# A fused transformer kernel on Trainium2: the down product of an expert pair runs two steps behind its up product's step instead of one

## The chip, the cores and the metric

The kernel runs on one core of one Trainium2 chip. The metric is the device time of one execution in microseconds (us). The core's engines each work through their own list of instructions in order and meet at semaphores: TensorE (PE in the profile, its weight loads PEld) multiplies matrices, VectorE (DVE) does elementwise work and reductions, ScalarE (ACT) does activation functions and copies, GpSimd (POOL) does elementwise work and gathers, SyncE (SP) issues DMAs.

## The reference, cut to what matters

The input is 16 sequences of 256 tokens, 128 features each (4096 tokens). Five layers follow one another, each with a layer norm and a residual: a mixture of experts that takes one of 8 experts for each token, causal softmax attention, the first mixture again, and then two kinds of layers that the change touches: a second mixture (here called the sparse mixture), a linear attention with decay, and the sparse mixture again with the same weights.

```python
x = x + 0.5 * L1_ffn(layernorm(x))      # sparse mixture, 32 experts, 6 of 40 logits count
x = x + L1_attn(layernorm(x))           # linear attention
x = x + 0.5 * L1_ffn(layernorm(x))      # sparse mixture again
# inside L1_ffn, for each expert e (W: gate, up 128 -> 64, down 64 -> 128):
y = silu(x @ Wg.T) * (x @ Wu.T) @ Wd.T
out = out + w[e][:, None] * y           # w is 0 for an expert that a token did not choose
```

All 32 experts are computed for all tokens; the routing weights are zero where a token did not choose the expert.

## The kernel before, in words

The first three layers run one after the other in stages of their own. The last three are written as one interleaved section (`f1_pe`, `f1_act`, `f1_dve`, `f1_pool`, `f1_sp`): the sparse mixture is computed in 16 passes (`PASSES`, lines 705 and 706), one for each of 8 chunks of 512 tokens in the first sparse layer and one in the second, and the linear attention of a chunk (`la_pe` and its companions) runs between the two passes of that chunk. A pass has 16 units (`U1`), one for each pair of experts, so there are 256 units; a unit works on a pair (128 hidden rows) and a chunk of 512 tokens.

The work of one unit u, across the engines:

- PE, `gates(u)`: three matmuls of 128x512 (weights and tokens split in a high and a low half of 16 bits), lines 1064 to 1066, into PSUM bank u % 2. It waits until ScalarE has emptied that bank (`f1_act`).
- PE, `ups(u)`: three more into bank 2 + u % 2. It waits until VectorE has emptied that bank (`f1_t2`).
- ScalarE, line 1123: silu of the gate bank into `gate`, a ring of three.
- VectorE, line 1191 (t1): the up bank times `gate`, in place in PSUM; line 1203 (t2): times the routing weights, into `t2`, a ring of two. t2 of unit u also waits for the subtraction of unit u-2.
- ScalarE, line 1129: the high half of `t2` into `h_hi`, a ring of four. ScalarE does it one step late, behind the silu of the next unit.
- GpSimd, line 1144: the low half, `t2 - h_hi`, into `h_lo`.
- PE, `down(u)`: three matmuls, lines 1087 to 1089, that add to bank ACC over the 16 units of a pass. It waits for the low half (`f1_lo`).

Every engine has a loop over steps u that writes this order out by hand. PE's step u is `gates(u + 2)`, `down(u - 1)`, `ups(u + 2)`, and then what routing (`pre_pe`) and the linear attention (`la_pe`) have at this step. At the end of a pass the sum goes back to tokens: ScalarE copies bank ACC into `yT` (line 1126) in its step 16q+2, PE transposes it in the same step (`by_token`, line 1097), and VectorE adds it to the residual in its step 16q+4 (`add`, line 1183).

Routing of the next pass is spread over the steps of the one before and the first 13 steps of its own (`pre_dve_a`, `pre_dve_b`, `pre_act`; o is the step counted from the pass's first unit). Of it the prediction speaks of three parts: ScalarE's exponential at o = 3 (line 883), for which the profile shows a table load ahead of it and another ahead of the silu behind it; VectorE's sum of the exponentials at o = 5 (line 801) with its reciprocal (line 847); and VectorE's scaling of the exponentials at o = 6 (line 804), which reads two operands from SBUF. In the first 16 steps GpSimd also gathers the remaining rows of the layer before (line 488).

Of the kernel before, what the change touches and what calls it, by code (L numbers as in the profile page):

```python
# [43 lines left out]
U1 = E1R // 2  # L44
# [18 lines left out]
def macaron(nc, t, out, stages):  # L63
    with ExitStack() as ctx:
# [5 lines left out]
        def S(name):  # L70
            if name not in sems:
                sems[name] = ctx.enter_context(nc.semaphore(name))
            return sems[name]
# [174 lines left out]
        def loaded(eng, *names):  # L248
            for n in names:
                eng.wait_ge(load_sem(n), 16 * (len(LOAD_GROUPS[group[n]]) if n in group else 1))  # L250

        def split_ready(eng, *names):
            eng.wait_ge(S("w_lo"), 1 + max(SPLIT_ORDER.index(n) for n in names))
# [65 lines left out]
        def link(v, ins):  # L319
            links[0] += 1  # L320
            ins.then_inc(S("dve_link"), 1)
            v.wait_ge(S("dve_link"), links[0])
# [45 lines left out]
        def cols(c, w=CW):  # L368
            return bass.ds(c * w, w)
# [337 lines left out]
        UNITS = len(PASSES) * U1  # L707
# [6 lines left out]
        def routing(u):  # L714

            p = u // U1 + 1
            return [(q, u - (q - 1) * U1) for q in (p, p + 1) if 0 <= q < len(PASSES)]

        def attending(u):
            return [(j, u - s) for j, s in enumerate(LA_STARTS) if 0 <= u - s <= 20]  # L720
# [149 lines left out]
        def pre_act(act, p, o):  # L870
            c = PASSES[p][0]
            if o in (-4, -3):
                act.wait_ge(S("f1_nmr"), p + 1)
                if p > 1:

                    act.wait_ge(S("p1_xT"), XH_DONE + p - 1)
                norm_act(act, xn[:, p % 2], c, 2 * (o + 4)).then_inc(S("p1_xn"), 1)
            elif o == -1:
                act.wait_ge(S("p1_xT"), XH_DONE + p + 1)
                act.activation(XH[:, cols(c)], PS[:, MISC, :], ACT.Copy).then_inc(S("p1_xh"), 1)  # L880
            elif o == 3:
                act.wait_ge(S("f1_shift"), p + 1)
                act.activation(ra, lg, ACT.Exp, scale=INV_A).then_inc(S("f1_exp"), 1)
            elif o == 12:
                act.wait_ge(S("f1_wT_ps"), p + 1)
                if p > 1:

                    act.wait_ge(S(f"f1_routed{p % 2}"), 16 * (p // 2))
                act.activation(wT[0:E1R, p % 2, :], PS[0:E1R, MISC, :], ACT.Copy).then_inc(S("f1_wT"), 1)
# [163 lines left out]


        H_BUF = 4
        TAIL = 5

        def f1_pe(pe):
            split_ready(pe, "wg", "wu", "wd", "cw")
            loaded(pe, "wq1", "wk1", "wv1", "wo1")  # L1060

            def project(u, nm, bank):
                w, tok = slice(u % U1 * P, (u % U1 + 1) * P), cols(PASSES[u // U1][0])
                pe.matmul(PS[:, bank, :], hi[nm][:, w], XH[:, tok], start=True, stop=False)  # L1064
                pe.matmul(PS[:, bank, :], hi[nm][:, w], XL[:, tok], start=False, stop=False)  # L1065
                return pe.matmul(PS[:, bank, :], lo[nm][:, w], XH[:, tok], start=False, stop=True)  # L1066

            def gates(u):
                if u >= 2:

                    pe.wait_ge(S("f1_act"), u - 1)
                project(u, "wg", u % 2).then_inc(S("f1_gate"), 1)

            def ups(u):
                if u >= 2:

                    pe.wait_ge(S("f1_t2"), u - 1)
                project(u, "wu", 2 + u % 2).then_inc(S("f1_up"), 1)

            def down(u):  # L1080
                k, j = u % U1, u % H_BUF
                if k == 0 and u:

                    pe.wait_ge(S("f1_yT"), u // U1)
                pe.wait_ge(S("f1_lo"), u + 1)
                w = slice(k * P, (k + 1) * P)
                pe.matmul(PS[:, ACC, :], hi["wd"][:, w], h_hi[:, j, :], start=k == 0, stop=False)  # L1087
                pe.matmul(PS[:, ACC, :], hi["wd"][:, w], h_lo[:, j, :], start=False, stop=False)  # L1088
                pe.matmul(PS[:, ACC, :], lo["wd"][:, w], h_hi[:, j, :], start=False, stop=k == U1 - 1).then_inc(S("f1_down"), 1)  # L1089

            def by_token(p):
                pe.wait_ge(S("f1_yT"), p + 1)
                if p + 2 < len(PASSES):

                    pe.wait_ge(S("f1_shift"), p + 3)
                for k in range(CHUNK_T):
                    ins = pe.transpose(PS[:, MISC, k * P:(k + 1) * P], yT[:, k * P:(k + 1) * P], ident[:, :])
                ins.then_inc(S("f1_y"), 1)

            for u in range(FIRST_UNIT, UNITS + TAIL):  # L1100
                if 0 <= u + 2 < UNITS:
                    gates(u + 2)
                if 1 <= u <= UNITS:
                    down(u - 1)
                if 0 <= u + 2 < UNITS:
                    ups(u + 2)
                if u > U1 and u % U1 == 2:
                    by_token(u // U1 - 1)
                for p, o in routing(u):
                    pre_pe(pe, p, o)  # L1110
                for j, r in attending(u):
                    la_pe(pe, j, r)

        def f1_act(act):
            loaded(act, "bq1")

            for u in range(FIRST_UNIT, UNITS + TAIL):
                if 0 <= u < UNITS:
                    act.wait_ge(S("f1_gate"), u + 1)
                    if u >= G_BUF:  # L1120

                        act.wait_ge(S("f1_t1"), u - G_BUF + 1)
                    act.activation(gate[:, u % G_BUF, :], PS[:, u % 2, :], ACT.Silu, scale=INV_A).then_inc(S("f1_act"), 1)  # L1123
                if u > U1 and u % U1 == 2:
                    act.wait_ge(S("f1_down"), u // U1 * U1)
                    act.activation(yT, PS[:, ACC, :], ACT.Copy).then_inc(S("f1_yT"), 1)
                if 1 <= u <= UNITS:
                    act.wait_ge(S("f1_t2"), u)
                    act.activation(h_hi[:, (u - 1) % H_BUF, :], t2[:, (u - 1) % 2, :], ACT.Copy).then_inc(S("f1_hi"), 1)  # L1129
                for p, o in routing(u):  # L1130
                    pre_act(act, p, o)
                for j, r in attending(u):
                    la_act(act, j, r)
# [40 lines left out]
        def f1_dve(v):  # L1174
            loaded(v, "eb", "bk1", "bv1", "bo1")
            v.wait_ge(S("la_Dm"), 1)
            link(v, v.tensor_scalar(plain["eb"][:, :], plain["eb"][:, :], H_SCALE, None, ALU.mult))

            def add(p):
                xc = X[:, chunk_tiles(PASSES[p][0]), :]  # L1180
                v.wait_ge(S("f1_xadded"), 2 * p + 2)
                v.wait_ge(S("f1_y"), p + 1)
                v.scalar_tensor_tensor(xc, PS[:, MISC, :].rearrange("p (k d) -> p k d", d=P), 0.5 * ROUTE_SCALE / (W_SCALE * H_SCALE), xc,
                                       ALU.mult, ALU.add).then_inc(S("f1_x"), 1)

            for u in range(FIRST_UNIT, UNITS + TAIL):
                b = u % 2
                if 0 <= u < UNITS:
                    v.wait_ge(S("f1_act"), u + 1)
                    v.wait_ge(S("f1_up"), u + 1)  # L1190
                    v.scalar_tensor_tensor(PS[:, 2 + b, :], PS[:, 2 + b, :], INV_A, gate[:, u % G_BUF, :], ALU.mult, ALU.mult)\  # L1191
                     .then_inc(S("f1_t1"), 1)
                for p, o in routing(u):
                    pre_dve_a(v, p, o)
                for j, r in attending(u):
                    la_dve_a(v, j, r)
                if 0 <= u < UNITS:
                    v.wait_ge(S("f1_t1"), u + 1)
                    v.wait_ge(S(f"f1_rows{u % W_BUF}"), 32 * (u // W_BUF + 1))
                    if u >= 2:  # L1200

                        v.wait_ge(S("f1_lo"), u - 1)
                    v.tensor_tensor(t2[:, b, :], PS[:, 2 + b, :], w_rows[:, u % W_BUF, :], ALU.mult).then_inc(S("f1_t2"), 1)  # L1203
                if u > U1 and u % U1 == 4:
                    add(u // U1 - 1)
                for p, o in routing(u):
                    pre_dve_b(v, p, o)
                for j, r in attending(u):
                    la_dve_b(v, j, r)
# [665 lines left out]
```

## Time and profile before

| what | us |
| --- | --- |
| median of 3 runs (lowest, highest) | 1422.25 (1419.78, 1423.93) |
| the profiled execution | 1421.14 |
| its span, first to last instruction | 1419.4 |
| interleaved section, first gate matmul to last down matmul | 784.7 to 1413.4 |
| TensorE busy over the span | 1155.6 (81%) |
| VectorE busy | 1015.5 (72%) |
| ScalarE busy | 735.4 (52%) |
| GpSimd busy | 680.7 (48%) |

How to read it: times in the trace count from the start of the span. The profile's matmuls overlap: one of 128x512 shows 0.38 us, but the next one starts 0.215 us later, so TensorE's idle time in the profile begins only when a modelled matmul has ended. "Idle before" names the engine whose semaphore ended the wait. The section's steady TensorE step (nine matmuls of 128x512) is visible in the trace's last stretch, where steps follow each other at 1.94 us.

### The profile page before, as it was taken

Reading aid. Unit: us, or ns where it says so; the run is one execution under the profiler, and the core shown is the slowest. Engines: PE = TensorE matmul, PEld = TensorE weight load, DVE = VectorE, ACT = ScalarE, POOL = GpSimd, SP = SyncE. Lnnn points to the kernel's source line nnn. Section 1 sums busy time; section 2 is a strip of 40 time slices with the busy share of each in tenths; the row PEclk is TensorE's granted clock in tenths of the full one; section 3 lists DMA queues with packets and bytes.
Section 4 is the critical chain, followed back from the end, with each engine's and each line's share of the span. In section 5 each row is a group of like instructions: output and inputs, shape, how many; then the busy total and the mean of one; then the engine's idle time right before and its main releaser. Section 6 shows DMA issues by size and latency. Waiting matters only on the chain.

```text
span 1419.4 us, 28036 instructions
## 1 busy us (share of the span) xinstructions
PE 1155.6 (81%) x9480; PEld 680.3 (48%) x9480; DVE 1015.5 (72%) x2461; ACT 735.4 (52%) x1221; POOL 680.7 (48%) x821
## 2 busy tenths in 40 slices
PE   1119995898999997417996889999999999999998
PEld 1117773466565664305775335454554444545443
DVE  5735554788888886554455778878878888888875
ACT  1223332354555554213333667777776676766664
POOL 4750141472333333472060786656655555565664
PEclk9999996898999997557999899999999999999999
DMA  7160110000000000024121533433333333433343
GB/s 240 37 217 24 33 53 15 15 18 1 2 1 0 0 0 2 6 72 139 31 54 31 127 118 107 115 102 102 116 111 109 106 105 107 115 112 114 128 133 100
DMA packets 90739, 107.15 MB, mean 75 GB/s; under 512 B 13806, under 2 KB 54512, under 8 KB 89980
## 3 DMA queue, kind: packets, MB, share of 16 engines
q1 hardware_dynamic: 86524, 97.19, 22.6%
q0 software_dynamic: 4096, 8.40, 2.1%
q8 instruction: 72, 1.18, 0.3%
q14 instruction: 47, 0.39, 0.1%
HBM read 88.76 MB, written 16.78 MB: 74 GB/s over the span
## 4 chain that ended last, share of the span: by engine, by line
PE 42%; DVE 19%; issue 19%; POOL 9%; ACT 7%; DMA 2%; SPq 2%; POOLq 0%; DVEq 0%; ACTq 0%
PE PS L1064 4%; POOL R L1642 4%; PE PS L1066 4%; PE PS L1065 4%; PE PS L587 3%; PE PS L575 3%; DVE PS L1191 3%; DVE R L1203 2%; PE PS L571 2%; PE PS L1087 2%; PE PS L1089 2%; PE PS L1088 2%; POOL R L1144 2%; PE PS L577 2%; PE PS L589 2%
## 5 line engine op out<-in xcount | busy, mean ns | idle before, releaser
L1144 POOL TENSOR_TENSOR R<-R 128x512 f16<-128x512 f32 x256 | 297.6, 1163 | 227.0 <-ACT R L1129 226.3
L1191 DVE SCALAR_TENSOR_TENSOR PS<-PS,R 128x512 f32<-128x512 f32 x256 | 177.1, 692 | 103.3 <-ACT R L1123 53.2
L1129 ACT ACTIVATE R<-R 128x512 f16<-128x512 f32 x256 | 160.6, 627 | 144.8 <-DVE R L1203 144.4
L1203 DVE TENSOR_TENSOR R<-PS,R 128x512 f32<-128x512 f32 x256 | 174.7, 683 | 5.6 <-POOL R L1144 2.1
L1123 ACT ACTIVATE R<-PS 128x512 f32<-128x512 f32 x256 | 150.7, 589 | 42.0 <-PE PS L1066 40.4
L488 POOL DMA_INDIRECT R<-sorted_y,pos x64 | 62.1, 970 | 159.1 <-DMA sorted_y<-R 144.9
L1457 ACT ACTIVATE R<-PS 128x768 f32<-128x768 f32 x128 | 103.6, 809 | 57.0 <-PE PS L1340 55.4
L642 ACT ACTIVATE R<-PS 128x512 f32<-128x512 f32 x96 | 57.3, 597 | 139.2 <-PE PS L577 127.7
L1087 PE MATMUL PS<-R,wd_hi 128*128 128x512 f16 x256 | 98.0, 383 | 29.9 <-POOL R L1144 28.8
L1639 POOL TENSOR_TENSOR carrier<-minus_half 128x1 f32<-128x1 f32 x128 | 25.2, 197 | 196.7 <-ACT R L1457 196.3
L679 DVE CAST R<-R 128x512 f16<-128x512 f32 x96 | 43.8, 456 | 105.1 <-PE PS L589 97.9
L1064 PE MATMUL PS<-XH,wu_hi 128*128 128x512 f16 x256 | 97.5, 381 | 3.4 <-DVE R L1203 3.1
L1064 PE MATMUL PS<-XH,wg_hi 128*128 128x512 f16 x256 | 97.7, 381 | 0.5 <-ACT R L1123 0.4
L1065 PE MATMUL PS<-XL,wg_hi 128*128 128x512 f16 x256 | 97.3, 380 | 0.0
L1065 PE MATMUL PS<-XL,wu_hi 128*128 128x512 f16 x256 | 97.3, 380 | 0.0
L1066 PE MATMUL PS<-XH,wu_lo 128*128 128x512 f16 x256 | 97.3, 380 | 0.0
L1089 PE MATMUL PS<-R,wd_lo 128*128 128x512 f16 x256 | 97.3, 380 | 0.0
L1088 PE MATMUL PS<-R,wd_hi 128*128 128x512 f16 x256 | 97.3, 380 | 0.0
L1066 PE MATMUL PS<-XH,wg_lo 128*128 128x512 f16 x256 | 97.3, 380 | 0.0
L480 POOL DMA_INDIRECT sorted_x<-R,pos x64 | 76.2, 1190 | 39.3 <-issue 39.3
L1530 DVE TENSOR_REDUCE R<-PS 128x2 f32<-128x512 f32 x128 | 87.0, 679 | 0.0
L587 PE MATMUL PS<-w_hi,R 128*128 x384 | 83.8, 226 | 0.2
(287 smaller groups left out, 3186.5 us busy)
## 6 DMA issues: line engine op xcount, KB each, us to landing
R<-routed SPq DMA_DIRECT2D x512, 128.0 KB, 3.0
R<-sorted_x SPq DMA_DIRECT2D x12, 512.0 KB, 6.6
sorted_y<-R SPq DMA_DIRECT2D x24, 256.0 KB, 2.3
R<-in_w SPq DMA_DIRECT2D x2, 2048.0 KB, 9.3
sorted_x<-zeros SPq DMA_DIRECT2D x12, 256.0 KB, 4.6
X<-in_x SPq DMA_DIRECT2D x4, 512.0 KB, 4.9
out<-X SPq DMA_DIRECT2D x8, 256.0 KB, 3.2
sorted_x<-R,pos POOLq DMA_INDIRECT x64, 2.2
```

What stands on the lines that cost most here:

```text
L587: pe.matmul(ps, h0_hi[:, k, h], w_hi, start=False, stop=False)
L1064: pe.matmul(PS[:, bank, :], hi[nm][:, w], XH[:, tok], start=True, stop=False)
L1065: pe.matmul(PS[:, bank, :], hi[nm][:, w], XL[:, tok], start=False, stop=False)
L1066: return pe.matmul(PS[:, bank, :], lo[nm][:, w], XH[:, tok], start=False, stop=True)
L1087: pe.matmul(PS[:, ACC, :], hi["wd"][:, w], h_hi[:, j, :], start=k == 0, stop=False)
L1088: pe.matmul(PS[:, ACC, :], hi["wd"][:, w], h_lo[:, j, :], start=False, stop=False)
L1089: pe.matmul(PS[:, ACC, :], lo["wd"][:, w], h_hi[:, j, :], start=False, stop=k == U1 - 1).then_inc(S("f1_down"), 1)
L1123: act.activation(gate[:, u % G_BUF, :], PS[:, u % 2, :], ACT.Silu, scale=INV_A).then_inc(S("f1_act"), 1)
L1129: act.activation(h_hi[:, (u - 1) % H_BUF, :], t2[:, (u - 1) % 2, :], ACT.Copy).then_inc(S("f1_hi"), 1)
L1144: g.tensor_tensor(h_lo[:, u % H_BUF, :], t2[:, u % 2, :], h_hi[:, u % H_BUF, :], ALU.subtract).then_inc(S("f1_lo"), 1)
L1191: v.scalar_tensor_tensor(PS[:, 2 + b, :], PS[:, 2 + b, :], INV_A, gate[:, u % G_BUF, :], ALU.mult, ALU.mult)\
L1203: v.tensor_tensor(t2[:, b, :], PS[:, 2 + b, :], w_rows[:, u % W_BUF, :], ALU.mult).then_inc(S("f1_t2"), 1)
```

## The change

PE's step u becomes `gates(u + 2)`, `down(u - 2)`, `ups(u + 2)`. What hangs on the last down of a pass moves one step with it: ScalarE's copy of bank ACC and PE's `by_token` go from step 16q+2 to 16q+3, VectorE's `add` from step 16q+4 to 16q+5. The section's loops get one more step at the end. Rings, waits and every instruction's operands stay as they are.

```diff
-        TAIL = 5
+        TAIL = 6
@@ f1_pe
             for u in range(FIRST_UNIT, UNITS + TAIL):
                 if 0 <= u + 2 < UNITS:
                     gates(u + 2)
-                if 1 <= u <= UNITS:
-                    down(u - 1)
+                if 2 <= u <= UNITS + 1:
+                    down(u - 2)
                 if 0 <= u + 2 < UNITS:
                     ups(u + 2)
-                if u > U1 and u % U1 == 2:
+                if u > U1 and u % U1 == 3:
                     by_token(u // U1 - 1)
@@ f1_act
-                if u > U1 and u % U1 == 2:
+                if u > U1 and u % U1 == 3:
                     act.wait_ge(S("f1_down"), u // U1 * U1)
                     act.activation(yT, PS[:, ACC, :], ACT.Copy).then_inc(S("f1_yT"), 1)
@@ f1_dve
-                if u > U1 and u % U1 == 4:
+                if u > U1 and u % U1 == 5:
                     add(u // U1 - 1)
```

## Rows read from the trace of the kernel before

**Rows 1.** The page's first line.

```profile
span 1419.4 us, 28036 instructions
```

**Rows 2.** Waits of the section: engine, line, released by: us in total, times, longest.

```profile
DVE PS L1191 <- ACT R L1123: 50.9, 33, 3.2
DVE PS L1191 <- PE PS L1066: 47.4, 78, 1.7
PE PS L1087 <- POOL R L1144: 28.0, 50, 1.6
```

**Rows 3.** Chain of waits: two pieces at which it leaves GpSimd for TensorE (start, us).

```profile
851.34 1.14 POOL R L1144
...
1356.72 1.17 POOL R L1144
```

**Rows 4.** One stretch: us, busy PE, PEld, DVE, ACT, POOL, clock, DMA share, GB/s.

```profile
800.00:840.00 40.00, 34.78 (x170) 14.01 (x169) 32.26 (x69) 23.76 (x41) 36.56 (x39) 1.00 0.47 127
```

**Rows 5.** Timeline of TensorE: start, us, line, operation, idle before and releaser.

```profile
852.53 0.39 PE L1087 MATMUL PS<-R,wd_hi 128*128 128x512 f16 x1 [1.62 <-POOL R L1144]
...
1079.22 0.39 PE L1087 MATMUL PS<-R,wd_hi 128*128 128x512 f16 x1 [0.93 <-POOL R L1144]
...
1334.90 0.38 PE L1066 MATMUL PS<-XH,wg_lo 128*128 128x512 f16 x1
1335.76 0.39 PE L1087 MATMUL PS<-R,wd_hi 128*128 128x512 f16 x1 [0.48 <-POOL R L1144]
```

**Rows 6.** Timeline of VectorE: the t2 that stands beside each of these waits.

```profile
851.03 0.68 DVE L1203 TENSOR_TENSOR R<-PS,R 128x512 f32<-128x512 f32 x1
...
1079.11 0.68 DVE L1203 TENSOR_TENSOR R<-PS,R 128x512 f32<-128x512 f32 x1
...
1334.61 0.68 DVE L1203 TENSOR_TENSOR R<-PS,R 128x512 f32<-128x512 f32 x1
```

**Rows 7.** Timeline of VectorE around the add and the scaling of exponentials.

```profile
1321.42 0.68 DVE L1183 SCALAR_TENSOR_TENSOR X<-PS,X 128x512 f32<-128x512 f32 x1
1322.02 0.69 DVE L1191 SCALAR_TENSOR_TENSOR PS<-PS,R 128x512 f32<-128x512 f32 x1
...
1324.49 1.11 DVE L804 SCALAR_TENSOR_TENSOR R<-R 128x160 f32<-128x160 f32 x1
...
1360.19 0.31 DVE L804 SCALAR_TENSOR_TENSOR R<-R 128x160 f32<-128x160 f32 x1
```

**Rows 8.** Timeline of GpSimd: the subtractions beside these two scalings.

```profile
1324.26 1.16 POOL L1144 TENSOR_TENSOR R<-R 128x512 f16<-128x512 f32 x1 [0.86 <-ACT R L1129]
...
1360.34 1.18 POOL L1144 TENSOR_TENSOR R<-R 128x512 f16<-128x512 f32 x1 [0.85 <-ACT R L1129]
```

**Rows 9.** The scaling of exponentials as a group, 790 to 1412 us.

```profile
L804 DVE SCALAR_TENSOR_TENSOR R<-R 128x160 f32<-128x160 f32 x15 | 12.8, 856 | 0.0
```

**Rows 10.** Timeline of ScalarE around the copy into yT, in two passes.

```profile
1237.96 0.62 ACT L1129 ACTIVATE R<-R 128x512 f16<-128x512 f32 x1
...
1349.02 0.60 ACT L1123 ACTIVATE R<-PS 128x512 f32<-128x512 f32 x1 [0.73 <-PE PS L1066]
1349.67 0.60 ACT L1126 ACTIVATE R<-PS 128x512 f32<-128x512 f32 x1
1350.16 0.62 ACT L1129 ACTIVATE R<-R 128x512 f16<-128x512 f32 x1
1350.96 0.60 ACT L1123 ACTIVATE R<-PS 128x512 f32<-128x512 f32 x1 [0.18 <-PE PS L1066]
1351.94 0.63 ACT L1129 ACTIVATE R<-R 128x512 f16<-128x512 f32 x1 [0.38 <-DVE R L1203]
1352.59 1.28 ACT L883 ACT_TABLE_LOAD   x1
```

**Rows 11.** Timeline of VectorE: t1 behind an add that was done early.

```profile
1162.39 0.70 DVE L1191 SCALAR_TENSOR_TENSOR PS<-PS,R 128x512 f32<-128x512 f32 x1 [1.82 <-ACT R L1123]
```

**Rows 12.** Timeline of TensorE: the last down.

```profile
1412.54 0.61 PE L1087 MATMUL PS<-R,wd_hi 128*128 128x512 f16 x1 [0.77 <-POOL R L1144]
```

## The prediction, made before the result was known

> **What bounds the kernel now.** I read the page first. The profiled execution took 1421.14 us around a span of 1419.4 us [rows 1], 1.1 us under the median of 1422.25. Only the interleaved section, 784.7 to 1413.4 us, is touched.
>
> The second view is the section's waits [rows 2]. TensorE stands before a down, because the low half of h is not there, 50 times for 28.0 us. A matmul's successor follows 0.215 us after its start though the profile shows 0.38 us, so each such wait hides 0.165 us more: 28.0 + 50 x 0.165 = 36 us lost. That is all that the change could give back if nothing else were late. But VectorE waits too: 50.9 us in 33 long waits for ScalarE's silu, 47.4 us in 78 short ones for TensorE. So the section alternates: in some stretches VectorE stands ready for TensorE, in others TensorE waits for VectorE, and a stall of TensorE in the second kind costs nothing.
>
> The third view, the chain of waits, says which stalls are on the path. It leaves GpSimd's subtraction directly for a down in only ten places behind the first pass, from 851.34 to 1356.72 [rows 3]. Up to 832 us it runs along GpSimd itself, which is busy 36.6 of 40 us there with gathers and subtractions [rows 4]; a later down frees nothing in that stretch.
>
> **The change part by part.**
>
> *The down's wait.* A down now has a whole step (nine matmuls of 0.215, 1.94 us, at least) more until it needs the low half, so I expect line 1087's wait nearly gone. Next late is the up product, which needs t2 of the unit two before it. The timeline prices this at each of the ten hand-overs as the smaller of the stall and the slack of t2 [rows 5, 6]:
>
> - 1335.76: the matmul before began at 1334.90, so the down could have begun at 1335.12; 0.64 lost. t2 ended at 1335.29, in time for an up at 1335.77. All 0.64 is won.
> - 852.53: 1.62 idle + 0.165 = 1.79 lost. t2 ended at 851.71, the up would have followed the down at 853.18; 1.3 can be won, of which the next step's t2 leaves about 0.9.
> - 1079.22, not one of the ten: 0.93 + 0.165 = 1.1 lost, but t2 ended only at 1079.79, where the up begins anyway. Nothing is won; the wait changes its line.
>
> The other eight, read the same way, give 0.1 to 0.65. The ten together: 4.5 us. From below it is 0 (if t2 is always as late as at 1079), from above the 36 us.
>
> *The add, one step later on VectorE.* It costs the same 0.60 us (1321.42 to 1322.02) in either step [rows 7], but its place matters. Behind it comes line 804, which scales the exponentials: 0.31 us in the pass at 1360.19, where it began before GpSimd's subtraction, and 1.11 us at 1324.49, where the subtraction had begun at 1324.26 and ran to 1325.42 [rows 7, 8]. It ended at 1325.60, 0.18 after the subtraction. So line 804 waits for GpSimd, and over 15 passes it takes 0.86 on average [rows 9]. With the add moved behind t2 of unit 16q+5, that t2, its high half and its subtraction come 0.60 earlier, and the add fills the time before line 804, which still begins at 1324.49. The subtraction then ends at 1324.82 and line 804 at 1325.00: 0.60 saved. Nine passes look like this one (1.0 to 1.1 us); in one the silu allows only 0.45. That is 5.25 us. Two with shorter waits give 0.3. Against it: in the pass where VectorE's next t1 waits 1.82 us for ScalarE right behind the add [rows 11], the add was free and now costs 0.6, less what line 804 saves there: 0.25. And at 1360.19 the subtraction would now come first and cost 0.2. Sum: 5 us won. Bounds: 9 x 0.80 = 7 if the whole excess of nine goes, and as much lost if such waits arise on other lines.
>
> For the size of this wait the Trainium skill has a rule, "SBUF — State Buffer", section "SBUF: two separate sides": GpSimd and a VectorE operation with two SBUF inputs take a shared pair of ports as an exclusive lock, the first to start keeps it for its whole instruction, and the other blocks fully. By that rule the wait ends with the subtraction, and a pass saves 0.60. If the two shared the ports instead, the 0.80 of excess spread over 0.93 us of overlap would leave 0.28 for the new 0.33 of overlap, and a pass would save 0.52, 0.7 us less over nine. That line 804 ends 0.18 after the subtraction in the long case, and is undisturbed where it came first, speaks for the rule.
>
> *The copy into yT, one step later on ScalarE.* It now stands between silu of unit 16q+3 and the high half of 16q+2, right ahead of the two table loads that VectorE's long waits hang on. In the pass at 1350.96 silu is followed by an idle 0.38 until t2 comes at 1351.94 [rows 10]. With the copy between, spaced as at 1349.02, 1349.67 and 1350.16, the high half begins 1.14 behind silu, at 1352.10: 0.16 later, and the table load with it. Six passes are like this (1.0 us). In two the high half follows silu without any idle (at 1237.96), and the copy's whole 0.65 is late: 1.3 us. In the others the idle before the high half is longer or ScalarE is busy throughout, so that the copy only changes places. Sum: 2.3 us lost. Bounds: 0 if TensorE's earlier gates cover it, 14 x 0.65 = 9 if no idle is left in any pass.
>
> *The transposes and the end.* by_token is the same four transposes one step on, beside TensorE's other work: 0. No DMA is moved; the store of a chunk waits for the add, which matters only for the last chunk, and there steps 257 to 261 hold nothing else, so the added step costs 0. At the end one down fewer stands before the last up, three matmuls or 0.65 us; TensorE was idle before the last down [rows 12], so the postponed down fits there: 0.65 won. If that idle were taken, 0.
>
> *Sum:* 4.5 + 5.0 + 0.65 - 2.3 = 7.9 us. 1421.14 - 7.9 = 1413.2 in the profile's own time, 1414.3 against the median; I say 1414.
>
> **The rivals.**
>
> - *The wait only changes its line* (0.18). Every stall is ended by t2 half a step later, as at 1079.22; VectorE's saving stays. 5.0 - 2.3 = 2.7 won: 1419.5. For it: in VectorE's stretches many ups are released by t2. Against: the slack of t2 at 1335 and 852.
> - *The subtraction's lock meets something else* (0.14). Line 804 is spared, but other operations with SBUF operands meet GpSimd instead. 4.5 + 0.65 - 2.3 = 2.9 won: 1419.4. For it: waits of this kind stand on several lines that follow. Against: VectorE, ScalarE and GpSimd move together, so later meetings should stay as they are.
> - *The copy into yT goes on the path* (0.10). Place: between silu of unit 16q+3 and the exponential's table load. Price: 0.65 in each of 14 passes, 9 us, decided by whether the idle before the high half falls under 0.5 us once TensorE is earlier; VectorE then waits longer for silu and spends there what it saves, so only the ten hand-overs are left: -9 + 4.5 = 4.5 slower, 1426.7. For it: 1237.96. Against: most idles hang on t2 and not on TensorE.
> - *TensorE's lost time comes back in full* (0.08): stalls that I count as nothing also go, because t2 is itself earlier. Half of the 36 us: 18, 1404. Against: VectorE has little idle time in those stretches.
>
> **How the numbers follow.** The forecast has 0.50. A measurement of this kernel tells about 0.3% from no change, 4.3 us: faster means under 1418.0. Faster: 0.50, 0.08 and a good half of the first rival, 0.10: 0.68. Within: the rest of it and the second, 0.22. Slower: 0.10. The range goes from the fourth rival, 1404, to just under the slower one, where the copy takes half of its price, 1421; what is left out is half of the fourth and most of the third, with some of the second, under 0.2.
>
> **What would show it.** The steps are right if line 1087's idle before falls from 28 us to a few, the up product's idle behind line 1203 rises by some of it, line 804 falls from 0.86 to about 0.5 us on average, and the high half ahead of the exponential's table load shows no idle before it. The first is wrong if line 1087 still waits for line 1144. The second is wrong if line 804 keeps its 0.86, or if what it loses turns up on lines 815, 753 or 821. The prediction as a whole fails if VectorE's waits for silu (50.9 us) grow by more than 5 us, or if the chain still leaves line 1144 for line 1087 in many places.

## The result and the profile after

The changed kernel took 1413.56 us (median of 5, 1410.93 to 1415.90) against 1422.78 us for the kernel before (5 runs): a ratio of 0.9937, 95% interval 0.992 to 0.9955, so 6 to 11 us faster. The forecast was 1414. The profiled executions differ by 7.2 us:

```profile
span 1412.2 us, 28036 instructions
```

Where 7.1 of them lie: t2 of unit 24, in the middle of the second pass, starts 0.35 us earlier (848.36 for 848.71), the last down 6.00 earlier (1406.54 for 1412.54 [rows 12]), and from there to the end 5.71 us pass instead of 6.82. So the section behind unit 24 gave 5.66 us and the tail 1.1. What happens ahead of unit 24 can't be put down to the change: over all traces below, the section's first matmul starts anywhere from 782.7 to 786.9. I therefore compare traces by the stretch from t2 of unit 24 to the last down.

The section's waits after (engine, line, released by: us in total, times, longest), to be held against [rows 2]; lines of PEld are weight loads that wait beside the matmuls, and their time is not to be added:

```profile
DVE PS L1191 <- ACT R L1123: 55.9, 34, 3.8
PEld PS L1064 <- DVE R L1203: 53.4, 59, 2.9
DVE PS L1191 <- PE PS L1066: 38.7, 65, 1.7
PE PS L1064 <- DVE R L1203: 25.6, 38, 2.4
...
PE PS L1087 <- POOL R L1144: 1.9, 3, 0.8
```

Read the last line first. The down's wait for the low half fell from 28.0 us in 50 waits to 1.9 in three. But line 1064, in TensorE the up product behind t2, now stands for 25.6 us in 38 waits. Before, it did so for 3.1:

```profile
PE PS L1064 <- DVE R L1203: 3.1, 9, 0.5
```

Most of TensorE's wait was not removed, it changed its line, and only the places where t2 was early gained. One such place is the hand-over priced in the prediction at 1335.76 [rows 5]; TensorE's timeline after (start, us), and VectorE's t2 ahead of it:

```profile
1329.67 0.38 PE L1064 MATMUL PS<-XH,wg_hi 128*128 128x512 f16 x1
1330.32 0.38 PE L1087 MATMUL PS<-R,wd_hi 128*128 128x512 f16 x1
1330.96 0.38 PE L1064 MATMUL PS<-XH,wu_hi 128*128 128x512 f16 x1
```
```profile
1329.81 0.68 DVE L1203 TENSOR_TENSOR R<-PS,R 128x512 f32<-128x512 f32 x1
```

Gate, down and up follow each other at 0.65 with no idle. The t2 of 1334.61 [rows 6] stands at 1329.81, 4.80 earlier; the up behind it stood at 1336.42 before and stands at 1330.96, 5.46 earlier. This hand-over gave 0.66, for a forecast 0.64.

VectorE's groups, to be held against [rows 9] (count, busy us, mean ns):

```profile
L804 DVE SCALAR_TENSOR_TENSOR R<-R 128x160 f32<-128x160 f32 x15 | 8.1, 539 | 0.0
L749 DVE TENSOR_TENSOR ln_a<-stats 128x4 f32<-128x4 f32 x22 | 7.2, 328 | 0.0
L754 DVE TENSOR_TENSOR ln_a<-ln_a 128x4 f32<-128x4 f32 x22 | 7.2, 327 | 0.0
L972 DVE TENSOR_TENSOR R<-R 128x512 f32<-128x512 f32 x8 | 7.2, 900 | 0.0
```

Line 804 fell from 12.8 to 8.1 us, a mean of 0.86 to 0.54, as forecast. Before, the other three took 6.6, 5.2 and 6.6: 3.2 us came back on them.

### The profile page after: what moved, and what is told of

The parts are those of the page before. It is cut to its first block, busy times and chain, and to the rows that moved or that the text cites. A ratio compares the mean times of both kernels' runs of the same rounds, so it can differ in the third digit from the quotient of the medians.

```text
span 1412.2 us, 28036 instructions
## 1 busy us (share of the span) xinstructions
PE 1149.6 (81%) x9480; PEld 683.2 (48%) x9480; DVE 1013.8 (72%) x2461; ACT 731.5 (52%) x1221; POOL 678.2 (48%) x821
## 4 chain that ended last, share of the span: by engine, by line
PE 44%; DVE 18%; issue 18%; POOL 8%; ACT 7%; DMA 2%; SPq 2%; POOLq 0%; DVEq 0%; ACTq 0%
PE PS L1064 4%; PE PS L1066 4%; PE PS L1065 4%; POOL R L1642 4%; PE PS L587 3%; PE PS L575 2%; DVE PS L1191 2%; DVE R L1203 2%; PE PS L571 2%; PE PS L1087 2%; PE PS L1089 2%; PE PS L1088 2%; PE PS L577 2%; PE PS L589 2%; PE PS L576 2%
## 5 line engine op out<-in xcount | busy, mean ns | idle before, releaser
L1064 PE MATMUL PS<-XH,wu_hi 128*128 128x512 f16 x256 | 98.2, 383 | 26.2 <-DVE R L1203 25.6
```

## The experiments

The theory: the gain is the sum of separate terms (hand-overs of the down, the add's place, minus the copy into yT). The main rival: the down's wait only changes its line and the add brings the gain. All twelve runs, with the ratio to the kernel before and the stretch of unit 24 to the last down in one trace:

| kernel | median us (before) | ratio, 95% | stretch us |
| --- | --- | --- | --- |
| before | 1422.78 | 1 | 563.83 |
| changed | 1413.56 (1422.78) | 0.9937, 0.992 to 0.9955 | 558.17 |
| add alone | 1417.89 (1421.43) | 0.9972, 0.9958 to 0.9985 | 561.60 |
| changed, add back | 1415.96 (1421.43) | 0.9952, 0.9934 to 0.997 | 559.48 |
| changed, copy back | 1424.91 (1421.43) | 1.0025, 1.0014 to 1.0035 | 568.38 |
| down alone | 1427.91 (1421.43) | 1.0044, 1.0028 to 1.006 | 570.79 |
| copy alone | 1432.42 (1422.37) | 1.0081, 1.0063 to 1.0098 | 574.74 |
| changed, down back | 1428.18 (1422.37) | 1.0044, 1.0027 to 1.0061 | 570.35 |
| high half on GpSimd | 1407.83 (1422.37) | 0.9906, 0.9889 to 0.9923 | 550.49 |
| and copy on VectorE | 1404.20 (1422.37) | 0.9879, 0.9862 to 0.9895 | 546.01 |
| add by pass | 1412.38 (1421.33) | 0.9934, 0.992 to 0.9948 | 555.61 |
| clear of the subtraction | 1402.48 (1421.33) | 0.9865, 0.985 to 0.9881 | 544.60 |
| changed, copy on VectorE | 1413.34 (1420.54) | 0.9946, 0.9932 to 0.9959 | 555.01 |
| combined | 1399.93 (1420.54) | 0.9853, 0.9837 to 0.987 | 542.25 |

### One part at a time

The add alone: `u % U1 == 4` becomes `== 5` at VectorE's add in the kernel before, with the section's one step more; PE and ScalarE keep their order.

> Kernel before with VectorE's add alone put one step later (16q+5); the down stays one behind, the copy into yT and by_token stay. If the add's term is real by itself (my theory; in the changed kernel's trace its passes gave about 2.8 us, 5.0 were forecast): 1417.5 to 1420 against a before of 1422.8, and line 804 takes about 0.5 us on average instead of 0.86. If the change's whole gain comes from the add (rival: the down's wait only changes its line): at or under 1416. If what line 804 saves is spent in full on other VectorE lines that GpSimd's subtraction now meets (rival: the lock meets something else): 1422 to 1424, with line 804 at 0.5 all the same.

It gained 2.2 us in the stretch, 0.28% in time. Line 804 took 8.3 us, as expected. The rival that gives the add the whole gain falls.

The changed kernel with only the add put back:

```diff
-                if u > U1 and u % U1 == 5:
+                if u > U1 and u % U1 == 4:
                     add(u // U1 - 1)
```

> Changed kernel with the add put back to step 16q+4; down two behind, copy into yT and by_token one step later as in the change. My theory (down's hand-overs 5.8, end about 1, copy into yT -2.8, add 2.8 of the 9.2 us won): about 1416.5, 2 to 4 us over the changed kernel. If the whole gain is the add's: 1421 to 1423. If the add gives nothing: 1413.5, the same as the changed kernel.

The median came out as expected, but in the stretch only 1.3 us went, for 2 to 4; the changed kernel's trace lost 0.8 us to a lower clock (last section) that this one did not, so the add's own part is some 2.1. Down and copy together keep 4.35 us of the stretch. Then the copy into yT was put back to ScalarE's step 16q+2, with the add at 16q+5, and in the next kernel with the add, `by_token` and the copy all back, so that the down alone was moved.

> Changed kernel with ScalarE's copy into yT put back to step 16q+2; everything else as changed. My theory (the later copy pushes the high half ahead of the exponential's table load and costs 2.3 to 2.8 us): 1410.8 to 1411.5, and the high half begins 0.16 to 0.65 earlier behind the silu of unit 16q+3 in eight or nine passes. Rival (the copy only changes places, since something else is late there): 1413 to 1414. If the copy now waits for the last down of the pass and holds ScalarE up: over 1414, and a wait of line 1126 for TensorE of some us.

> The down alone two behind: the add back at 16q+4, copy into yT and by_token back at 16q+2. My theory: the hand-overs (5 to 6) and the end (about 1) are won, nothing is paid for the copy: 1415.5 to 1417.5, and line 1087 waits under 4 us. Rival (the down's wait only changes its line): 1421.5 to 1423. If TensorE's lost time is what counts: 1410 or less.

Both missed by over 10 us, in the direction of slower. For the copy put back, the case named last came out, that it waits for the last down of the pass; for the down alone it had not been thought of. The waits, the same line in both kernels, say why:

```profile
ACT R L1126 <- PE PS L1089: 32.3, 16, 3.3
```

The copy, which hardly waited before, stands 2.0 us in each pass for the last down of that pass, and the high half and the table load behind it on ScalarE stand with it. VectorE's waits for silu rise to 73 us. Now the other way round, in the kernel before: the copy and `by_token` one step later, the down where it was; and the changed kernel with only the down put back:

```diff
-                if 2 <= u <= UNITS + 1:
-                    down(u - 2)
+                if 1 <= u <= UNITS:
+                    down(u - 1)
```

> Kernel before (down one behind, add at 16q+4) with ScalarE's copy into yT and by_token one step later alone (16q+3). With the down two behind the copy must move, or it waits 2 us for the last down of each pass; here the last down is early, so this run shows the copy's own price. My theory (the copy now stands ahead of the exponential's table load, forecast 2.3 us lost, with 0.16 to 0.65 in nine passes): 1423.5 to 1424.5 at a before of 1421.5. Rival (the copy leaves a place where it cost as much): 1421 to 1422. Rival (it is the copy's move that brings the gain, and not the down's): under 1419.

> Changed kernel with the down one behind again; the add, the copy into yT and by_token stay one step later. The difference to the changed kernel is the down's own step. My theory (add 2 to 3.5 won, copy 2.3 lost, down's hand-overs and the end 5.5 to 7): 1419.5 to 1421.5 at a before of 1421.5, and line 1087 waits about 26 us for line 1144 again. Rival (the down's wait only changes its line): 1414 or less, equal to the changed kernel.

Both missed again: the two are slower than the kernel before, by 10.9 and 6.5 us in the stretch, and no case named ahead said so. The waits of the copy-alone kernel:

```profile
PEld PS L1087 <- ACT R L1126: 26.5, 15, 2.5
PE PS L1087 <- ACT R L1126: 19.1, 15, 2.0
```

The first down of a pass writes the bank that the copy reads, so now TensorE waits for the copy, in all 15 passes. Down alone costs 7.0 us, copy alone 10.9, both together gain 4.35: they are one edit. The gain of the down can be had only with the copy's move, and the copy's price can't be read by undoing it.

### What stands ahead of the table load

So the copy's price was looked for in other ways. The changed kernel with the high half of unit 16q+2 made by GpSimd, from the third pass on (14 units):

```diff
-                if 1 <= u <= UNITS:
+                if 1 <= u <= UNITS and not by_pool(u - 1):
...
+                    if by_pool(u):
+                        g.wait_ge(S("f1_t2"), u + 1)
+                        g.tensor_copy(h_hi[:, u % H_BUF, :], t2[:, u % 2, :]).then_inc(S("f1_hp"), 1)
...
```

> Changed kernel with the high half of unit 16q+2 (13 units, from the third pass on) made by GpSimd instead of ScalarE, so that the exponential's table load follows the copy into yT at once; GpSimd stands idle 2.9 us there. If what ScalarE does between the silu of unit 16q+3 and the table load is on the path, as my term for the copy into yT says: 0.5 to 0.64 in each of 13 passes, 6.5 to 8.3 us under the changed kernel, some 1405 to 1407, and VectorE's waits for silu fall from 56 to about 48 us. Rival (VectorE's wait there is ended by something else, or GpSimd's copy makes the subtraction and the next t2 late): 1413 or more.

The stretch became 7.7 us shorter, 6.9 of it without the 0.8 of lower clock in the changed kernel's trace, and VectorE's waits for silu fell to 46.5, both as expected; the median, 1407.83, is 1 us above what was expected. ScalarE's timeline of this kernel:

```profile
1306.24 0.60 ACT L1132 ACTIVATE R<-PS 128x512 f32<-128x512 f32 x1
1306.85 1.28 ACT L883 ACT_TABLE_LOAD   x1
```

The table load follows the copy at once, in one of the passes in which VectorE waited 2.56 us for the silu behind it. ScalarE's order between that silu and the load is on the path. Next the copy left ScalarE, too (VectorE's `tensor_copy` ahead of t1 of unit 16q+3):

> As the run before it (high half of unit 16q+2 on GpSimd), and the copy into yT made by VectorE ahead of t1 of unit 16q+3 instead of by ScalarE. ScalarE then has nothing between that silu and the table load. If that stretch is the path: another 0.5 in each of 14 passes, 6 to 7 us, some 1399 to 1401. Against it VectorE's copy delays t1 and t2 of unit 16q+3 by about 0.15 to 0.6, which costs nothing as long as VectorE waits over 1 us for the next silu. Rival (VectorE becomes the path there): no faster than the run before it.

Another 4.5 us of the stretch, less than the 6 to 7 expected. In passes 4, 9 and 11 to 14 the two traces move apart by 0.60 to 0.65 at the table load, as expected, and VectorE still waits for that silu there (1.3 to 1.4 us in the last four). Passes 2, 5 and 8 gain nothing in the end, and passes 12 and 14 hand 0.5 to 0.6 back some nine units on. What takes it there is not shown. Last, the copy on VectorE with the high half left on ScalarE:

> Changed kernel with the copy into yT alone made by VectorE, ahead of t1 of unit 16q+3; the high half stays on ScalarE. The copy can't be moved by itself within ScalarE's order without meeting the down, so this run takes it off ScalarE. If ScalarE's work between the silu of unit 16q+3 and the exponential's table load is on the path (my theory: what stands there costs its own time): 0.3 to 0.65 in each of 14 passes, 4 to 7 us under the changed kernel, 1406 to 1409 at a before of 1421.5. Rival (most of the copy lies in idle time there, as with the 0.16 forecast for six passes): 1 to 2.5 us under it, 1410 to 1412. If VectorE's copy is late itself: 1413 or more.

This comes nearest to the copy's own price; what the copy costs on VectorE, where it takes 0.68, is in it. ScalarE of the changed kernel, and then of this one, in the same pass:

```profile
1310.55 0.60 ACT L1123 ACTIVATE R<-PS 128x512 f32<-128x512 f32 x1 [0.73 <-PE PS L1066]
1311.20 0.60 ACT L1126 ACTIVATE R<-PS 128x512 f32<-128x512 f32 x1
1311.70 0.62 ACT L1129 ACTIVATE R<-R 128x512 f16<-128x512 f32 x1
1312.34 1.28 ACT L883 ACT_TABLE_LOAD   x1
```
```profile
1311.24 0.60 ACT L1123 ACTIVATE R<-PS 128x512 f32<-128x512 f32 x1 [0.73 <-PE PS L1066]
1312.22 0.63 ACT L1126 ACTIVATE R<-R 128x512 f16<-128x512 f32 x1 [0.38 <-DVE R L1203]
1312.87 1.28 ACT L883 ACT_TABLE_LOAD   x1
```

From silu to the load it is 1.79 us with the copy and 1.63 without: 0.16, because without the copy the high half waits 0.38 for t2. From one pass to the next the shift between the two traces moves by 0.16 in this and four other passes and by 0.65 in two, the two sizes of the forecast, beside 0.49 in one early pass, where none was forecast. The stretch is 3.16 us shorter, of which 0.83 belong to a lower clock (last section): 2.3 for the copy. The rival was nearer, since most of the copy lies in idle time. In the medians nothing shows (0.9946 against 0.9937); 2 to 3 us are less than runs of this kernel differ among themselves, so this verdict rests on the traces alone.

### Where the add's gain went

The changed kernel with the add back at 16q+4 in two passes only:

```diff
-                if u > U1 and u % U1 == 5:
+                if u > U1 and u % U1 == (4 if u // U1 in (4, 9) else 5):
                     add(u // U1 - 1)
```

> Changed kernel with the add back at step 16q+4 in the passes q = 4 and 9 alone, and at 16q+5 elsewhere. My theory of why the add gave 2.2 us in the traces instead of 5.0: in these two passes line 804 is spared, but statistics of the linear attention (lines 749 and 753 in pass 4, line 972 in pass 9) come to stand beside GpSimd's subtraction instead and wait 0.65, 0.80 and 0.80 us, and behind the second TensorE runs some steps at its lower clock. Against the same kernel with the add at 16q+4 throughout, pass 4 lost 0.73 and pass 9 lost 1.02 and 0.8 behind it: so 2.5 us under the changed kernel, some 1410 to 1412 at a before of 1422, and those three lines without their wait. Rival (the loss hangs on something that the earlier passes brought along): within 1 us of the changed kernel.

VectorE and then GpSimd in pass 4 of the changed kernel:

```profile
959.36 0.79 DVE L749 TENSOR_TENSOR ln_a<-stats 128x4 f32<-128x4 f32 x1
...
961.88 0.95 DVE L753 TENSOR_SCALAR mean<-ln_a 128x4 f32<-128x4 f32 x1
```
```profile
958.98 1.15 POOL L1144 TENSOR_TENSOR R<-R 128x512 f16<-128x512 f32 x1 [0.69 <-ACT R L1129]
961.64 1.16 POOL L1144 TENSOR_TENSOR R<-R 128x512 f16<-128x512 f32 x1 [1.51 <-ACT R L1129]
```

Both operations on four elements a partition end within 0.04 us of the end of the subtraction beside them (960.13 and 962.80). With the add back, VectorE in the same pass:

```profile
959.05 0.20 DVE L749 TENSOR_TENSOR ln_a<-stats 128x4 f32<-128x4 f32 x1
...
960.38 0.15 DVE L753 TENSOR_SCALAR mean<-ln_a 128x4 f32<-128x4 f32 x1
...
961.11 0.97 DVE L804 SCALAR_TENSOR_TENSOR R<-R 128x160 f32<-128x160 f32 x1
```

The wait is back on line 804, and the two are free: 0.75 us won in this pass. In pass 9 it is line 972 of the changed kernel that stands beside the subtraction:

```profile
1159.60 1.48 DVE L972 TENSOR_TENSOR R<-R 128x512 f32<-128x512 f32 x1
```
```profile
1159.37 1.16 POOL L1144 TENSOR_TENSOR R<-R 128x512 f16<-128x512 f32 x1 [0.53 <-ACT R L1129]
```

With the add back, line 972 takes 0.68, and 1.02 is won. Another 0.80 behind it makes 2.56 in all for an expected 2.5. But these 0.80 are time at TensorE's lower clock, and not shown to be a price of the add's place: the run with the copy on VectorE has the add in its later place and line 972 at 1.47 us, and is spared them as well. So 1.77 us are shown as the add's. The medians (0.9934, 0.9937) don't tell the two kernels apart; the shift between the traces does, as it stays within 0.05 us in all other passes.

Whether such waits can be moved out of the way was tried on the kernel with the high half on GpSimd and the copy on VectorE: moments, lines 804, 815 and 821 moved from between t1 and t2 to right behind t2, and the add last in its step.

> The run with the high half on GpSimd and the copy on VectorE, and beside it VectorE's small operations with SBUF operands moved from between t1 and t2, where GpSimd subtracts, to right behind t2: both steps of the moments of the layer norms together, line 804 behind the reciprocal, line 815 ahead of the cast, line 821 behind the product that it follows, and the add last in its step. Lines 749 to 756, 804, 815 and 821 spend 38 us in waits of this kind in that run. If they wait for the subtraction and VectorE is the path there: most of 25 to 30 us of these waits goes, about 6 us come back as short gaps between dependent operations, and half of the rest shows in the time: 8 to 14 us under that run, 1390 to 1396 at a before of 1422. Rival (the subtraction waits instead and hands the time on, or TensorE is the bound there): within 3 us of that run.

A miss; the rival came out, with 1.4 us of the stretch. VectorE's groups, without and with the move (line 821 is 868 in the second, 818 is 810):

```profile
L753 DVE TENSOR_SCALAR mean<-ln_a 128x4 f32<-128x4 f32 x22 | 13.1, 596 | 0.0
...
L821 DVE TENSOR_SCALAR x_mul<-x_mul 128x4 f32<-128x4 f32 x15 | 9.1, 607 | 0.0
...
L818 DVE TENSOR_TENSOR R<-R 128x128 f16<-128x128 f32 x15 | 7.3, 489 | 0.0
...
L758 DVE TENSOR_SCALAR ve<-ln_a 128x4 f32<-128x4 f32 x22 | 4.2, 189 | 0.0
```
```profile
L810 DVE TENSOR_TENSOR R<-R 128x128 f16<-128x128 f32 x15 | 13.3, 884 | 0.0
L758 DVE TENSOR_SCALAR ve<-ln_a 128x4 f32<-128x4 f32 x22 | 9.9, 448 | 0.3
L753 DVE TENSOR_SCALAR mean<-ln_a 128x4 f32<-128x4 f32 x22 | 7.6, 346 | 0.8
...
L868 DVE TENSOR_SCALAR x_mul<-x_mul 128x4 f32<-128x4 f32 x15 | 3.9, 258 | 0.5
```

Lines 753 and 821 lost 10.7 us, and what still stood between t1 and t2, lines 818 and 758, took 11.7 more: the next operation in the queue meets the same subtraction. Four other moved lines lost 13 us, so the single durations fell. But small operations overlap, and VectorE's busy time in the stretch, in which what overlaps counts once, fell only from 468.0 to 466.0 us, while its short gaps (up to 0.15 us) rose from 4.0 to 7.3.

### All that gained, together

The copy on VectorE, the high halves of 16q+2 on GpSimd and those ahead of the linear attention's exponential too, the add by pass:

> The run with the high half on GpSimd and the copy on VectorE, with two steps more: the add at 16q+4 in the passes q = 4 and 9, and GpSimd also makes the high half of the unit ahead of the linear attention's exponential (seven units), behind whose table load VectorE waits 0.6 to 2.4 us for silu. If both add to what was won: 2.5 from the add's places, 0.5 in five of the seven, 4 to 5 us under that run, 1399 to 1400.5 at a before of 1421.5. Rival (GpSimd is late with its subtraction there, since it adds a bias in these steps): 1403 or more.

1399.93 us, 0.9853 of the kernel before: the stretch is 542.25, 3.8 under the kernel that it is built on (4 to 5 expected) and 15.9 under the changed one, 0.8 of it that trace's lower clock. Its median and its stretch are the lowest of all, though its interval overlaps that of the kernel clear of the subtraction.

## Why the prediction was right or wrong, step by step

- **The down's wait.** Right in kind: line 1087 waits 1.9 us, line 1064 took up 22.5 us of the 26.1 that went, as forecast for places like 1079.22 [rows 5]. Behind the first pass the chain leaves line 1144 at 902.34, at 930.41 and in the tail alone, none of them for a down, where it had the ten hand-overs of [rows 3]. Read as steps in the shift between the traces, the ten gave 5.8 us, for 4.5; the term was 1.3 too small. The one at 852.53 gave 1.2 for 0.9, the other nine 0.16 to 0.73. What I did not see is that this term has a condition. My working took the down and the copy into yT as two edits with two prices; one without the other is 7 or 11 us slower. So the 5.8 are read from the traces place by place; the runs show the down and the copy together only, at 4.35.
- **The add.** Line 804 fell to 0.54 us on average, and ten passes gave 0.22 to 0.60 each. But the step's size failed: 2.2 us by the add alone, 2.8 by adding up its passes in the changed kernel, for 5.0. The mishap was forecast as a rival (the lock meets something else), and held for two passes of 14: 1.75 us lost in passes 4 and 9, where I had put the pass of [rows 11], which is pass 9, at 0.25 lost and pass 4 among the winners. That is about 2.1 of the 2.2 us that are missing. My argument against it, that the engines move together and later meetings stay as they are, is wrong where an operation that stood behind the add now stands ahead of it. The Trainium skill, "SBUF — State Buffer", section "SBUF: two separate sides", lets VectorE's side of the lock be an operation with two SBUF inputs, or one in a two-port mode. Line 753 has one SBUF input, and its end at 962.83, beside the subtraction's at 962.80, fits the second kind; lines 749 and 972 are of the first, as line 804 is.
- **The copy.** 2.3 us forecast, 2.3 in the run that takes it off ScalarE: 0.16 in five passes for a forecast six, 0.65 in two as forecast, and 0.49 in one that the forecast had at nothing. As an edit by itself the move does not exist (above).
- **The end.** The 0.65 for one down fewer ahead of the last up was counted twice. The shift between the traces is -6.0 at t2 of unit 237 and at the last down, so nothing is won in between: as I read it, the down that is missing ahead of the last up was already what the last hand-over gained (0.73 there). Instead the tail was 1.1 us shorter, for a cause that is not shown to be the change's. With the add alone, the last downs stand with the same waits as before. TensorE's timeline there, and its stretches (after the five engines: clock, DMA share, GB/s) for that kernel and the kernel before:

```profile
1407.35 0.39 PE L1087 MATMUL PS<-R,wd_hi 128*128 128x512 f16 x1 [1.24 <-POOL R L1144]
...
1408.94 0.39 PE L1087 MATMUL PS<-R,wd_hi 128*128 128x512 f16 x1 [0.77 <-POOL R L1144]
```
```profile
1406.40:1411.40 5.00, 2.30 (x10) 0.84 (x10) 0.78 (x2) 1.23 (x2) 2.05 (x2) 1.00 0.00 0
```
```profile
1410.00:1415.00 5.00, 2.60 (x8) 0.81 (x9) 0.59 (x1) 1.23 (x2) 2.04 (x2) 0.74 0.00 0
```

The waits are 1.24 and 0.77 in one, 1.25 and 0.77 in the other; yet the last down takes 0.39 at clock 1.00 in the one and 0.61 in the other [rows 12], where the clock fell to 0.74, part of it at the 1.2 GHz level. Its spacing doubled from 0.22 to some 0.4, and the time from there to the end was 5.71 against 6.82. In the kernel with the copy alone the last down is slow, too (0.59); in the other twelve traces it takes 0.39, also in the changed kernel with the down back, whose waits are 1.25 and 0.77 as well. What decides it stays open.

- **The whole.** 7.9 us forecast; the profiled execution gave 7.2, with 1.1 of it from that clock and 0.35 ahead of unit 24. In the stretch between, the parts as measured, 5.8 + 2.8 - 2.3, less 0.8 for the lower clock around 1163 (below), make 5.5 of the 5.66. That the forecast time came out is in part luck: an add's term 2 to 3 us too large and an end counted twice stood against hand-overs 1.3 too small, and two falls of the clock, one in each trace, were in no term. The bound that I named for failure, 5 us more of VectorE's waits for silu, was just reached (50.9 to 55.9), and the kernel still got faster. About 2 us of the rise stand in the passes where the copy is late; the rest need cost nothing, as a t1 that is ready earlier waits longer for a silu that hangs on a table load. In pass 1 the t2 ahead of that wait comes 0.97 earlier, the wait grows from 1.97 to 2.92, and the t2 behind it comes when it did. It was a bad sign to choose.

## What to carry to other kernels

Before moving one stage of a pipeline, list the buffers that it shares with a neighbour: a writer and a reader of one bank move as one edit, and taking one back tells about their conflict, not about the other's price. Where a wait is removed, price it at each place by the slack of what releases the next wait; the total of the wait says little (28 us here, of which some 6 were won). A stall that comes from a position in the order may only pass to another line when the operation that shows it is moved: ask what comes to stand there.

## What the runs showed of the hardware beyond this

- GpSimd's cast of 128x512 from f32 to f16 takes about as long as ScalarE's (0.62), where its subtraction of the same size takes 1.16. GpSimd, idle for 2.9 us behind that subtraction in pass 13 of the changed kernel, took the work and the stretch got shorter. Its groups in the kernel with the high half on GpSimd (count, busy us, mean ns):

```profile
L1155 POOL TENSOR_TENSOR R<-R 128x512 f16<-128x512 f32 x252 | 292.5, 1162 | 194.6 <-ACT R L1135 192.9
...
L1151 POOL CAST R<-R 128x512 f16<-128x512 f32 x14 | 9.0, 642 | 5.0 <-DVE R L1214 4.9
```

- TensorE's clock can fall in a stall in one kernel and not in an equal one in another. In the changed kernel, line 1064 at 1163.16 followed 2.36 us of idle, and the stretch reads

```profile
1160.00:1165.00 5.00, 2.64 (x9) 1.37 (x8) 5.00 (x14) 1.11 (x2) 1.68 (x2) 0.83 0.21 70
```

with matmuls spaced 0.43 instead of 0.22 up to 1166, part of the time at the 1.2 GHz level. That cost 0.8 us. In the changed kernel with the copy back the same up follows 2.36 us of idle, too, at 1170.39, and is spaced 0.22, at a granted clock of 1.00 from 1167 to 1172. In the kernel with the copy on VectorE it follows 2.24 us, and the clock stays as well:

```profile
1165.94 0.39 PE L1064 MATMUL PS<-XH,wu_hi 128*128 128x512 f16 x1 [2.24 <-DVE R L1203]
```
```profile
1165.00:1170.00 5.00, 4.06 (x21) 2.57 (x22) 5.00 (x19) 2.32 (x4) 2.31 (x2) 1.00 0.22 77
```
